# A gated state-space mixer over eight groups: the group loop replaced by eight copies of its body in each engine's program

**Profiler page.** One profiled execution on the slowest core, in us unless ns is written; L12 is line 12 of the kernel. 1 busy time (PEld: TensorE's weight loads), 2 busy tenths in 40 slices (PEclk: granted clock), 3 DMA queues, 4 the chain that ended last, 5 costly groups with the idle time before them and its releaser, 6 DMA issues.

```text
span 1732.4 us, 31795 instructions
## 1 busy us (share of the span) xinstructions
PE 1677.2 (97%) x9960; PEld 1381.8 (80%) x9960; DVE 1401.4 (81%) x2307; ACT 1173.0 (68%) x2438; POOL 873.8 (50%) x650
## 2 busy tenths in 40 slices
PE   6889999999999999999999999999999999999978
PEld 6678878888788887888788887888878888788867
DVE  7779985799849997599966998489984999859984
ACT  3268872788638885488836887278863788458870
POOL 2236661467505664167623666057651666326663
PEclk9999999999999999999999999999999999999999
DMA  3333220322112221222113222033212222123213
GB/s 111 120 131 104 80 67 14 134 92 91 48 73 92 81 81 39 98 82 96 52 37 122 86 92 64 21 114 104 81 45 90 82 85 69 37 98 104 68 50 121
DMA packets 78665, 141.00 MB, mean 81 GB/s; under 512 B 18320, under 2 KB 20368, under 8 KB 77328
## 3 DMA queue, kind: packets, MB, share of 16 engines
q1 hardware_dynamic: 78480, 138.73, 24.9%
HBM read 132.41 MB, written 6.30 MB: 80 GB/s over the span
## 4 chain that ended last, share of the span: by engine, by line
PE 81%; issue 6%; POOL 4%; DVE 2%; ACT 1%; DMA 0%; POOLq 0%; SPq 0%; DVEq 0%; ACTq 0%
PE ps L785 40%; PE ps L815 19%; PE ps L867 6%; PE ps L878 6%; PE ps L854 6%; PE ps L841 3%; POOL wl L675 1%; POOL xdl L681 1%; DVE acc L1111 1%; PE ps L794 1%; PE ps L825 1%; POOL sqa L705 1%; POOL lm L689 1%; POOL th L761 0%; PE ps L831 0%
## 5 line engine op out<-in xcount | busy, mean ns | idle before, releaser
L785 PE MATMUL ps<-xnT_hi,wh 128*128 128x512 f32 x1144 | 473.8, 414 | 17.9 <-issue 11.7
L785 PE MATMUL ps<-xnT_hi,wl 128*128 128x512 f32 x1144 | 450.4, 394 | 0.0
L785 PE MATMUL ps<-xnT_lo,wh 128*128 128x512 f32 x1144 | 449.2, 393 | 0.0
L969 ACT ACTIVATE lm<-cb,sTg 128x128 f32<-128x128 f32 x1024 | 325.4, 391 | 115.0 <-PE ps L815 115.0
L696 POOL TENSOR_TENSOR gT<-y,zb 128x512 f32<-128x512 f32 x128 | 244.2, 1908 | 210.0 <-DVE y L1192 209.9
L1111 DVE SCALAR_TENSOR_TENSOR acc<-ps,cpar,acc 128x1023 f32<-128x1023 f32 (+2 forms) x216 | 276.8, 1282 | 48.4 <-ACT acc L949 42.4
L681 POOL TENSOR_TENSOR xdl<-xdt,sTg 128x512 f32<-128x512 f32 x128 | 137.4, 1074 | 282.3 <-DVE xdt L1150 252.6
L785 PEld LDWEIGHTS ps<-xnT_hi,wh 128*128 128x128 f32 x1144 | 216.4, 189 | 67.0 <-issue 29.2
L675 POOL TENSOR_TENSOR wl<-wraw,wh 128x512 fp32r<-128x512 f32 x141 | 183.3, 1300 | 156.4 <-ACT wh L942 156.4
L785 PEld LDWEIGHTS ps<-xnT_hi,wl 128*128 128x128 f32 x1144 | 215.8, 189 | 49.4
L785 PEld LDWEIGHTS ps<-xnT_lo,wh 128*128 128x128 f32 x1144 | 217.0, 190 | 38.8
(11 more groups left out here) (209 smaller groups left out, 3017.3 us busy)
## 6 DMA issues: line engine op xcount, KB each, us to landing
cb<-cum_rows SPq DMA_DIRECT2D x128, 512.0 KB, 3.9
wraw<-wt_in SPq DMA_DIRECT2D x144, 256.0 KB, 2.7
ow<-owt_in SPq DMA_DIRECT2D x8, 2048.0 KB, 7.7
xin<-x_in SPq DMA_DIRECT2D x8, 256.0 KB, 4.7
ffn_factor<-ff SPq DMA_DIRECT2D x8, 256.0 KB, 4.6
xc<-ffn_factor SPq DMA_DIRECT2D x8, 256.0 KB, 2.9
xc<-x_in SPq DMA_DIRECT2D x8, 256.0 KB, 3.0
out<-th SPq DMA_DIRECT2D x8, 256.0 KB, 2.0
```

Of the source, the lines that this page charges most:

```text
L785: mm = pe.matmul(bank(proj_bank(n, h)), wt[:, n % 3, k * P:(k + 1) * P], xt[:, k, sl(h)], start=i == 0, stop=i == 3 * KT - 1)
L969: i = act.activation(lm[:, 2 * h + a, chunk(c)], cb[:, a, chunk(cc)], ACT.Relu, bias=sT[:, 0, cc, 2 * p + a:2 * p + a + 1], scale=-1.0)
```

**Timings so far.**

| | us |
|---|---|
| median of 3 runs | 1737.35 (1736.45 to 1739.12) |
| the profiled execution's own time | 1734.17 |
| its span | 1732.4 |
| PE busy | 1677.2 (97%) |
| DVE busy | 1401.4 (81%) |
| ACT busy | 1173.0 (68%) |
| POOL busy | 873.8 (50%) |
| mean granted TensorE clock | 0.994 |

**Reference program.**

```python
proj = input_states @ in_proj_w.T                 # gate, x and B and C, dt
xBC = silu(conv1d(xBC, conv_w, width 4, causal) + conv_b)
Ldec = exp(cum_i - cum_j), lower triangle only    # cum: running sum of dt * A
scores = einsum(Cc, Bc) * Ldec * dt
y = einsum(scores, xc) + einsum(Cc * exp(cum), prev) + D * x   # prev: states carried over chunks
g = y * silu(gate)
g = g * rsqrt(mean(g*g over the group) + EPS) * norm_w
s = g @ out_w.T
out = x + s * silu(ffn(xn))
```

**Modification.** In each of the five programs the hardware loop over groups 1 to 6 becomes a Python loop, so that its body is written out six times, with `g` a plain number. `need` then takes its first branch, a wait on a constant. Group 0 and group 7 stay as they are, and so does the order of the instructions within a group.

```diff
             group(0, True)
-            with sp.Fori(1, G - 1) as g:
+            for g in range(1, G - 1):
                 group(g, False)
             group(G - 1, False, True)
...
-            with pool.Fori(1, G - 1) as g:
+            for g in range(1, G - 1):
                 group(g, False)
...
-            with pe.Fori(1, G - 1) as g:
+            for g in range(1, G - 1):
                 group(g, False)
...
-            with act.Fori(1, G - 1) as g:
+            for g in range(1, G - 1):
                 group(g, False)
...
             dve.wait_ge(const[0], 1)
-            with dve.Fori(1, G - 1) as g:
+            for g in range(1, G - 1):
                 group(g, False)
```

**Estimate beforehand.** The prediction took PE to bound the kernel in the loop; register waits 2.3 us plus jumps 4.8 us made 7.1 us off 1737.35, so 1730.2 us, 8 in 10 between 1726.5 and 1734.0.

**Outcome.** The kernel needs nearly the same time, 0.17% less.

| | before | after |
|---|---|---|
| median, 22 runs each | 1737.28 us (1735.85 to 1740.85) | 1736.40 us (1726.84 to 1738.72) |
| ratio, 95% interval | | 0.9983 (0.9976 to 0.9991) |
| profiled execution: time, span | 1734.17, 1732.4 us | 1735.52, 1733.8 us |
| PE busy | 1677.2 us | 1683.3 us |
| mean granted TensorE clock, profiled execution | 0.994 | 0.988 |

The written-out kernel is 0.17% faster by the ratio, about 3 us (0.0017 of 1737), and 0.9 us faster by the medians, where 7.1 us were forecast. Its 22 runs are not of one piece: four took 1726.84 to 1729.90 us at a mean granted clock of 0.993 to 0.995, sixteen (the profiled execution among them) took 1735.52 to 1738.72 us at 0.988 to 0.990, and two lie between (1733.36 and 1733.51 us, at 0.992 and 0.991).

What follows compares the result with a forecast made beforehand.

Steps and rivals of the forecast that it cites:

- PE bounds the kernel in the loop: Six-pair stretch of the loop: PE busy all 106.43 of 106.43 us at full clock, so the product rate does not move.
- Register waits cost 0.39 us a group, 2.3 us in all: Six pairs within a group: 106.04 us with constant waits, 106.43 us with register waits; 2.3 us saved over six groups.
- Most of the jump's gap goes back to a wait for DVE: Group passages: 2.53 us idle at the jump; without a jump, a 1.96 us wait for DVE's low half instead.
- A passage without a jump takes 52.42 us, so five jumps are worth 4.8 us: Group passages: 52.42 us without a jump, 54.41, 53.05 and 52.67 with one; mean price 1.0, five jumps 4.8 us.
- The exit into group 7: Passage out of the loop into group 7: counted as nothing.
- The sum is taken off the median, 1737.35 us: Whole kernel: 2.3 + 4.8 = 7.1 us off 1737.35 gives 1730.2 us.
- The slower rival: Straight code in each group: instruction fetch stalls PE, 2 us more than the jumps cost; about 1742 us, slower 0.06.
- the bytes to stay alike: Instruction fetch, whole kernel: the bytes of instructions fetched should stay alike after the write-out.

**Why the prediction was wrong: the clock took back what the jump gave.**

A passage is here the stretch of some 53 us from the last of a group's eight pairs of tiles to the group's output products, which PE makes at the head of the next group; there are seven, and five of them held a jump back of the loop.

The main cause of the small outcome: with the group loop written out PE (the matmul engine, TensorE) no longer stands idle at a group's head, but 1.88 us later in the program, ahead of the output products, and after that wait TensorE's clock falls from 2.4 to 1.2 GHz for some products: behind the first few, their starts lie 0.42 us apart in place of 0.23. That costs 1.55 us (12.94 against 11.39 us for the same 48 products) in six of the seven passages of the profiled execution, 9.3 us. With PE kept busy in that wait by eight spare products, whose result is overwritten, the written-out kernel took 1726.89 us in place of 1736.40, and the clock stayed full in every passage. Four of the 22 runs of the written-out kernel took 1726.84 to 1729.90 us, at mean granted clocks of 0.993 to 0.995 against 0.988 to 0.990 in the sixteen that took 1735.52 us or more; that these four had fewer falls is what their clocks suggest, but no trace of them was taken.

- **PE bounds the kernel in the loop.** Right, but for the passages, where PE waits: of the chain that ended last PE held 81% of the span before and 54% after, because the chain then runs through POOL, ACT and DVE up to the late half. With PE's program alone written out the kernel took 1737.82 us and PE showed the same waits and falls of the clock as with all five; with the loop kept in PE's program alone it took 1738.73 us, and PE's gap at the head was back.
- **Register waits cost 0.39 us a group, 2.3 us in all.** Right: six pairs of the written-out body take 106.04 us, as group 0 did, and 106.40 us with the loop put back in PE's program alone, where before it was 106.43 us.
- **Most of the jump's gap goes back to a wait for DVE.** Right: the gap of 2.53 us at the head went, and a wait of 1.88 us for DVE's low half came ahead of the outputs.
- **A passage without a jump takes 52.42 us, so five jumps are worth 4.8 us.** This step failed. The 52.42 us were read from one passage, group 0 to 1, which had the 1.96 us wait and kept full clock. The six written-out ones took 53.85 to 53.94 us at a granted clock of 0.97. The prediction saw a clock of 0.97 in one passage with a jump and put it down to the jump's gap, as a cost that would go with it. It did not ask whether the wait which comes in place of the gap would bring a fall of its own. The exit into group 7, counted as nothing, failed the same way: the first outputs there went from 11.39 us at full clock to 12.94 us. In the two profiled executions the five passages with a jump came out 2.2 us longer, not 4.8 us shorter. Without the fall the step holds: with PE kept busy the passages take 52.3 to 52.4 us, and the kernel 1726.89 us.
- **The sum is taken off the median, 1737.35 us.** The 7.1 us were read from an execution of 1734.17 us at a mean granted clock of 0.994, quicker than all 22 timed runs. In 19 other runs of the kernel before the clock was 0.987 to 0.993, so the timed runs probably hold more falls than the two in that trace; no trace of them was taken. It would explain why full clock in every passage brings 3.3 us more than the 1730.2 us forecast, and why falls of 9.3 us leave a small gain and not a loss.
- **The slower rival, instruction fetch stalling PE in straight code.** It did not come: PE's pairs run without an idle stretch, and 1.84 MB of instructions were fetched in place of 2.27 MB, where the prediction expected the bytes to stay alike.

What stays open is why the same wait does not always bring the fall. At the first passage of the written-out kernel 1.88 us left the clock full, at the next six it did not; with PE's program alone written out, all seven fell. Waits of 1.96 and 1.94 us in the kernel before left it full. Gaps of 2.58 and 2.05 us at jumps brought a fall there, gaps of 2.53, 2.46 and 2.11 us did not. With the loop put back in PE's program alone a wait of 1.95 us at the first passage brought one. Rows of the kernel before, from PE's timeline (start, us, instruction, [idle before <-releaser]), stand below; a first product of 0.79 us in place of 0.49 marks the two falls, and the other three passages went at full clock:

```profile
447.09 0.79 PE L785 MATMUL ps<-xnT_hi,wh 128*128 128x512 f32 x1 [2.58 <-issue]
...
857.07 0.49 PE L785 MATMUL ps<-xnT_hi,wh 128*128 128x512 f32 x1 [2.46 <-issue]
...
1060.88 0.79 PE L785 MATMUL ps<-xnT_hi,wh 128*128 128x512 f32 x1 [2.05 <-issue]
...
1266.32 0.49 PE L785 MATMUL ps<-xnT_hi,wh 128*128 128x512 f32 x1 [2.11 <-issue]
...
1477.70 0.50 PE L815 MATMUL ps<-zb_r,gh 128*128 128x512 f32 x1 [1.94 <-DVE gT_r L1204]
```

Length alone does not order these rows. The Trainium skill, page "TensorE: Matmul & The Clock Gate", Part 1 ("The HAM clock gate"), says that the clock is set by how busy PE has been recently, and that this watch runs on by itself and does not begin anew with the kernel, so that the same work can meet it differently from run to run. Runs of the written-out kernel do differ, with mean clocks of 0.988 to 0.995, but no run here tests that this is the reason.

**What to carry to other kernels.**

Before a stall on TensorE is taken away, look for where PE will stand idle next, and price that wait twice: its own length, and the slower products that may follow once PE has begun again. Read a stretch's granted clock over all repeats of it, not one, because the passage from which the price was read, group 0 to 1, was the only one of seven that kept its clock once the loop was written out. A short wait may be filled with products that nothing reads, or made shorter at its producer: on top of the write-out the first came to 0.64% less than the kernel before, and the second, one constant, to 0.96% less. Neither was tried on the kernel with the loop, so how much of this needs the write-out is not shown.

**What the runs showed of the hardware.**

- Behind the waits of 1.86 to 1.89 us ahead of the outputs the first two to four products start at the usual pace or near it, and only then are starts 0.42 us apart: the idle time and its price lie in different rows. Behind two of the loop's gaps in the kernel before, of 2.58 and 2.05 us, the first product was already slow (0.79 us in place of 0.49).
- Waits of 1.24 to 1.28 us brought no fall in any of seven passages of one execution, waits of 1.86 to 1.89 us one in six of seven of another.
- A jump back cost PE 2.05 to 2.58 us of idle time at the loop's head, and 0.25 to 0.63 us net at full clock (52.67 to 53.05 against 52.42 us), because the data behind it were late anyway.
- In the written-out kernel the six passages with a fall followed each other 204.7 us apart, from output start to output start; the heads of the loop in the kernel before came 203.8 to 205.6 us apart. Whether the even spacing has to do with the fall coming every time is not shown.
